# Linear attention with a ternary MLP on eight cores: output products a turn later, state scaling on GpSimd, clips moved

### What is the reference?

```python
def attn(x, Wq, Wk, Wv, Wg, Wo):          # x: 4 x 4096 x 1024, 8 heads of 128
    q, k = _l2norm(x @ Wq), _l2norm(x @ Wk)    # per head
    v = x @ Wv
    alpha = sigmoid(x @ Wg)
    def step(S, qkva):
        q_t, k_t, v_t, a_t = qkva
        S = a_t[..., None] * S + k_t[..., None] * v_t[:, :, None, :]
        return S, einsum('bhkv,bhk->bhv', S, q_t)
    return scan(step, 0, (q, k, v, alpha)) @ Wo

def bitlinear(x, w, b):                    # act_quant: 8 bits a row; weight_quant: -1, 0, 1
    return act_quant(rmsnorm(x)) @ weight_quant(w).T + b

x = layernorm(x + attn(x, ...))
x = layernorm(x + bitlinear(gelu(bitlinear(x, w1, b1)), w2, b2))   # 1024 -> 4096 -> 1024
```

### What does the change do?

Four things. `outs(u)` of TensorE, with `out_scale(u)` of VectorE, moves into the next turn, behind that turn's gate product. The four `scale_state` operations of VectorE become one operation on GpSimd over the four states, `scale_states`, with the products of decays that the additions use already (PX). The four state additions then stand in a row, ahead of the key decay. Of the clips of a unit the first is made behind the query decay of its own turn, the others in the next turn behind the scan.

```diff
--- before.py
+++ after.py
@@ -401,6 +401,7 @@
                 pool.wait_ge(dec_p, u + 1)
                 if u >= 2:
                     pool.wait_ge(st_add, pn(u - 1))
+                    pool.wait_ge(st_dec, qn(u - 1))
                 px, pp = PX[u % 2].unsqueeze(2), PP[u % 3]
                 if s:
                     last = unit(u - 1)[3] // 128 - 1
@@ -421,9 +422,21 @@
                                    NR[u % 2][:, 4:4 + np_].unsqueeze(2).broadcast_to([128, np_, 128]),
                                    ALU.mult).then_inc(val_rk)
 
+            def scale_states(u):
+                m = qn(u)
+                pool.wait_ge(dec_x, u + 1)
+                pool.wait_ge(st_add, pn(u) + 3)
+                if m:
+                    pool.wait_ge(o_mm, m)
+                pool.tensor_tensor(TS.rearrange("p (t n) -> p t n", n=128),
+                                   RS[u % 2].rearrange("p (t n) -> p t n", n=128),
+                                   PX[u % 2].unsqueeze(2).broadcast_to([128, 4, 128]), ALU.mult).then_inc(st_dec)
+
             for u in range(-1, NU):
                 if u + 1 < NU:
                     pair_product(u + 1)
+                if u >= 0 and has_q(u):
+                    scale_states(u)
                 if 0 <= u + 1 < NU:
                     scale_v(u + 1)
                     if has_q(u + 1):
@@ -554,9 +567,9 @@
                     ps_ = slice(p * 128, (p + 1) * 128)
                     pe.matmul(ps_o[:, ps_], AM[:, ps_], VS[u % 2][:, ps_], start=(p == 0), stop=False,
                               skip_group_check=True)
+                pe.wait_ge(st_dec, m + 1)
                 for p in range(4):
                     ps_ = slice(p * 128, (p + 1) * 128)
-                    pe.wait_ge(st_dec, 4 * m + p + 1)
                     mm = pe.matmul(ps_o[:, ps_], QD[m % 2][:, ps_], TS[:, ps_], start=False, stop=True,
                                    skip_group_check=True)
                 mm.then_inc(o_mm)
@@ -574,6 +587,8 @@
             for u in range(NU):
                 if u + 2 < NU:
                     gate(u + 2)
+                if u and has_q(u - 1):
+                    outs(u - 1)
                 if u >= 0 and has_q(u):
                     scores(u)
                 if u >= 0:
@@ -586,8 +601,6 @@
                     if has_q(u + 1):
                         query(u + 1)
                 norms(u + 1)
-                if has_q(u):
-                    outs(u)
                 if u == F1 or u == F2:
 
                     wi = 0 if u == F1 else 1
@@ -628,6 +641,7 @@
                     mm.then_inc(f_mm2)
 
 
+            outs(NU - 1)
             pe.wait_ge(ld_wo, 16)
             pe.wait_ge(sc_mask, NQ)
             pe.wait_ge(st_add, H8 * NTA)
@@ -916,7 +930,7 @@
                     v.wait_ge(kv_mm, u + 1)
                     v.wait_ge(dec_x, u + 1)
                 if p + 1 == n // 128:
-                    v.wait_ge(st_dec, 4 * qn(u))
+                    v.wait_ge(st_dec, qn(u))
                 if k:
                     v.wait_ge(st_add, k)
                 if s == 0 and p == 0:
@@ -924,17 +938,6 @@
                 else:
                     v.scalar_tensor_tensor(new, old, PX[u % 2][:, p:p + 1], ps_u[:, p * 128:(p + 1) * 128],
                                            ALU.mult, ALU.add).then_inc(st_add)
-
-            def scale_state(u, p):
-
-                m = qn(u)
-                old = RS[u % 2][:, p * 128:(p + 1) * 128]
-                if p == 0 and m:
-                    v.wait_ge(o_mm, m)
-                v.wait_ge(st_add, pn(u) + p)
-                before = PP[u % 3][:, p - 1, 1:2] if p else PP[(u - 1) % 3][:, unit(u - 1)[3] // 128 - 1, 1:2]
-                v.tensor_scalar(TS[:, p * 128:(p + 1) * 128], old, before, PP[u % 3][:, p, 0:1],
-                                ALU.mult, ALU.mult).then_inc(st_dec)
 
             def out_scale(u):
                 m = qn(u)
@@ -983,39 +986,33 @@
                     clamp(0)
                 mean_v(i)
             for u in range(NU):
-                jobs = tern_pieces(u - 1)[-1:] + tern_pieces(u)[:-1]
+                jobs = tern_pieces(u - 1)[1:]
                 if u == F1 or u == F2:
                     mean_sum(0 if u == F1 else 1)
                 if u == F1 + 1 or u == F2 + 1:
                     limits(0 if u == F1 + 1 else 1)
-                for i in jobs[0:1]:
-                    clip(i)
-                if u >= 0 and has_q(u):
+                if u and has_q(u - 1):
+                    out_scale(u - 1)
+                if has_q(u):
                     score_mask(u)
                 if u + 2 < NU:
                     scan(u + 2)
-                if u >= 0:
-                    for p in range(2):
-                        add_state(u, p)
-                        if has_q(u):
-                            scale_state(u, p)
-                if 0 <= u + 1 < NU:
+                for i in jobs:
+                    clip(i)
+                for p in range(unit(u)[3] // 128):
+                    add_state(u, p)
+                if u + 1 < NU:
                     key_decay(u + 1)
-                if u >= 0 and has_q(u):
-                    for p in range(2, 4):
-                        add_state(u, p)
-                        scale_state(u, p)
                 clamp(u + 1)
-                if 0 <= u + 1 < NU and has_q(u + 1):
+                if u + 1 < NU and has_q(u + 1):
                     query_decay(u + 1)
-                if u >= 0 and has_q(u):
-                    out_scale(u)
-                for i in jobs[1:]:
+                for i in tern_pieces(u)[0:1]:
                     clip(i)
                 for i in mean_pieces(u):
                     if i in MEAN_V:
                         mean_v(i)
-            for i in tern_pieces(NU - 1)[-1:]:
+            out_scale(NU - 1)
+            for i in tern_pieces(NU - 1)[1:]:
                 clip(i)
```

### Where does the old version spend its time?

How to read it: one execution, slowest core, us unless ns; L and a number is a source line. 1 busy time by engine, 2 the same in 40 slices (tenths; PEclk the granted TensorE clock), 3 DMA queues, 4 the chain that set the end, 5 groups by cost and what they waited for, 6 DMA issues and landing times.

```text
span 977.4 us, 16856 instructions; the slowest of 8 cores (967.8 to 977.4 us)
## 1 busy us (share of the span) xinstructions
PE 843.7 (86%) x4640; PEld 397.7 (41%) x4692; DVE 733.8 (75%) x1447; ACT 508.2 (52%) x854; POOL 161.0 (16%) x196
## 2 busy tenths in 40 slices
PE   2999887887887787813889999999999999999995
PEld 0444444443443444411334444444444444444442
DVE  0026877887797989933688889888898888988882
ACT  1336777877787887811345344353534445343441
POOL 2001222333333333410100000000000000000000
PEclk9999998999898999967989999999999999999999
DMA  8996897887877686494223414343443524323132
GB/s 132 168 236 197 251 241 213 210 198 207 215 232 199 210 218 198 152 227 110 48 56 76 100 52 108 75 99 71 81 108 65 109 57 95 76 64 67 29 80 86
DMA packets 147628, 132.39 MB, mean 135 GB/s; under 512 B 121680, under 2 KB 121808, under 8 KB 146640
## 3 DMA queue, kind: packets, MB, share of 16 engines
q1 hardware_dynamic: 142032, 116.09, 44.7%
q0 software_dynamic: 5504, 15.21, 10.6%
HBM read 108.72 MB, written 12.58 MB: 124 GB/s over the span
## 4 chain that ended last, share of the span: by engine, by line
PE 62%; DVE 14%; issue 10%; DMA 7%; ACT 6%; DVEq 1%; ACTq 0%; SPq 0%; POOL 0%; POOLq 0%
PE pt L624 23%; PE ps L615 22%; PE ps L605 5%; PE ps L470 4%; DVE work L925 3%; PE pt L458 3%; PE ps L458 3%; DVE tern L971 3%; DMA stg<-w1t 2%; DMA xT<-xdm 2%; DVE work L873 2%; DMA xT<-od 2%; PE ps L480 1%; DVE work L936 1%; ACT work L674 1%
## 5 line engine op out<-in xcount | busy, mean ns | idle before, releaser
L615 PE MATMUL ps<-tern,xT 128*128 128x512 fp8e4 x1024 | 229.7, 383 | 17.9 <-DMA xT<-xT 11.5
L615 PEld LDWEIGHTS ps<-tern,xT 128*128 128x128 bf16 x1024 | 100.8, 99 | 142.4 <-issue 24.5
L444 POOL TENSOR_TENSOR work<-work,stg 128x1024 f32<-128x1024 f32 x16 | 38.0, 2374 | 453.0 <-DVE work L1068 453.0
L624 PE MATMUL pt<-tern,vt 128*128 128x512 fp8e4 x512 | 111.8, 379 | 0.0
L1086 DVE SCALAR_TENSOR_TENSOR vt<-ps,scp,stg 128x512 f32<-128x512 f32 x128 | 89.7, 741 | 15.9 <-PE ps L615 15.6
L795 ACT ACTIVATE vt<-vt 128x1024 f32<-128x1024 f32 x64 | 66.0, 1053 | 32.5 <-DVE vt L1086 32.3
L470 PE MATMUL ps<-xT,wts 128*128 128x512 bf16 (+1 forms) x310 | 77.6, 397 | 2.0 <-issue 1.5
L1092 DVE TENSOR_REDUCE sct<-vt 128x1 f32<-128x1024 f32 x64 | 77.4, 1212 | 1.5 <-ACT vt L795 1.2
L952 DVE TENSOR_REDUCE wmp<-stg 128x1 f32<-128x1024 f32 x29 | 34.5, 1210 | 57.0 <-DMA stg<-w1t 57.0
L420 POOL TENSOR_TENSOR work<-vt,work 128x512 bf16<-128x512 bf16 (+1 forms) x40 | 39.9, 996 | 223.7 <-ACT work L727 217.1
L781 ACT ACTIVATE wts<-work 128x1024 f32<-128x1024 f32 x16 | 16.9, 1057 | 112.3 <-DVE work L1033 112.3
(11 more groups left out here) (127 smaller groups left out, 1349.6 us busy)
## 6 DMA issues: line engine op xcount, KB each, us to landing
stg<-w1t SPq DMA_DIRECT2D x64, 512.0 KB, 6.4
stg<-w2t SPq DMA_DIRECT2D x64, 512.0 KB, 5.4
wts<-xtm SPq DMA_DIRECT2D x16, 512.0 KB, 3.6
xT<-xdm POOLq DMA_DIRECT2D x4, 1024.0 KB, 34.6
od<-work SPq DMA_DIRECT2D x32, 128.0 KB, 5.5
out<-work SPq DMA_DIRECT2D x8, 512.0 KB, 3.0
out<-stg SPq DMA_DIRECT2D x8, 512.0 KB, 2.9
tern<-wv POOLq DMA_DIRECT2D x2, 1024.0 KB, 20.2
```

The costliest lines, as they stand in the source:

```text
L615: mm = pe.matmul(ps[s % 4][:, 0:512], N1T[t % 2][:, c * 128:(c + 1) * 128], tern[:, c * 4096 + s * 512:c * 4096 + (s + 1) * 512], start=(c ...
L624: mm = pe.matmul(ps_z[half], N2F[t % 2][bb][:, c2 % 8 * 128:(c2 % 8 + 1) * 128], tern[:, 32768 + c2 * 1024 + half * 512:32768 + c2 * 1024 ...
```

### What were the times without the change?

| | |
|---|---|
| time, median of 3 runs | 977.47 us |
| time of the profiled execution | 978.89 us |
| its span, slowest core | 977.4 us (967.8 to 977.4 over the cores) |
| busy over the span: TensorE, VectorE, ScalarE, GpSimd | 843.7, 733.8, 508.2, 161.0 us |
| 100 to 150 us: TensorE, VectorE, ScalarE, GpSimd busy; granted clock | 43.80, 41.13, 37.85, 14.14 us; 0.93 |
| 200 to 250 us: the same | 39.41, 39.78, 35.92, 17.37 us; 0.93 |
| 350 to 410 us: the same | 47.45, 55.41, 49.87, 23.94 us; 0.97 |
| chain that ended last, by engine | TensorE 62%, VectorE 14%, issue 10%, DMA 7%, ScalarE 6% |

### What did the forecast say?

The prediction took a loop through VectorE and ScalarE, with TensorE dragged along, to bound the attention stage. Wins of 5, 4 and perhaps 5 us less 3 us lost made 11 us won: 966 us, between 953 and 980.

### What happened to the run time?

Run time went down by 2.8%.

The changed kernel takes 951.18 us (median of 4 runs, 947.76 to 955.26); the ratio to the kernel before is 0.972, 95% interval 0.9672 to 0.9767, which is some 27 us less (26.3 by the two medians). Some executions of any of these kernels ran in a slower, disturbed state with a lower granted clock; they are left out of all ratios. The forecast was 966 us, from 953 to 980: the direction was right, the gain more than twice as large.

What follows compares the result with a forecast made beforehand.

Steps and rivals of the forecast that it cites:

- Earlier gates give perhaps 5 us: Attention stage: gate products that start earlier on TensorE were to win perhaps 5 us of the 11 us.
- TensorE's 28.3 us of waits: Ahead of the output products, TensorE waits 28.3 us for the scaled states; nearly all of it should go.
- ScalarE's 16.7 us for the gate: ScalarE waits 16.7 us for the late gate product; most of it should go with TensorE's waits.
- the loop through the clamp: Attention stage: scan to clamp on VectorE 3.9 us, ScalarE's work to the logarithm's end 4.0 us, then the next scan.
- The scalings, 0.6 us a unit: Four scalings of 339 ns leave VectorE; alternating with dependent additions, they free about 0.6 us of the loop, not 1.4.
- The GpSimd pass: The new state scaling on GpSimd was to cost some 1.3 us, hidden behind about 4 us of other work.
- Two in the loop were to cost 1.4 us: Second and third clips, now between scan and additions, taken at 0.7 us each; two in each of the last 13 units.
- 5 and 4 us won and 3 lost: Scalings against clips: first 9 units win 5 us, next 17 win 4 us, last 13 or so lose 3 us.
- The forecast's strongest case against: Clips cost their full 985 ns in the loop and TensorE's gain buys nothing: 987 us; slower given 0.16.

### Why was the prediction wrong in size?

**The main cause.** The win comes from the output products' move behind the next gate product. Made alone (with the output scaling) in the kernel before, it took the kernel to 952.96 us (ratio 0.9725, where the whole change has 0.972); taken out of the changed kernel, it left 973.47 us (0.9942). The other two parts cancel once the outputs are moved: on top of the moved outputs the new clip places cost some 9 us (0.9725 to 0.9818), and the scalings on GpSimd won them back (0.9818 to 0.972). The kernel before had two loops through its engines. One goes scan, additions, key decay, clamp, norms, exponential, logarithm, scan. The other goes through TensorE: key-value products, additions and scaled states, output products, then, only because TensorE works in order, the gate product, its exponential and logarithm, the turned keys, the next key-value products. The outputs are needed by nothing in the loop; ahead of the gate they tied it to the last scaled state. Behind the gate, the second loop is cut: the exponential's wait for the gate product went from 14.6 us to 0.0 in the stretch of 100 to 370 us, and over 35 turns the stretch from the clamp to the next scan fell from 168.4 to 138.8 us.

**"Earlier gates give perhaps 5 us": the step that failed.** The forecast added up its gain from terms, and for the gate products that now start earlier it had 5 us. It saw TensorE's 28.3 us of waits and ScalarE's 16.7 us for the gate and said that most would go, which is right (23.6 became 5.2 and 14.6 became 0.0 from 100 to 370 us). It still entered only 5 us: it took the loop through the clamp for the only one and TensorE as merely dragged along. The runs put this term at 22 us (outputs taken out of the change) to 27 us (outputs moved alone). That the second loop set the pace in many turns is read from the traces (the exponential waited for the gate 13 times between 100 and 370 us); that cutting it gives the time is what the runs showed. In the changed kernel the wait is as large as the loss: with the outputs put back the exponential waited 20.0 us up to 370 us, and 35 stretches from clamp to scan took 19.9 us more. In the kernel before it accounts for a little over half of the 27.0 us that the outputs moved alone won there (14.6 us up to 370 us, 16.7 up to 410). VectorE's output scaling, moved with them, no longer waited its 11.3 us for the norms ahead of clips and scan (0.9 us after); that this is the rest is an inference, and no run isolated it.

**Not the clock, mostly.** A gate product behind a standing TensorE was often slow: 12 large projection products of the kernel before took over 2.3 us between 106 and 380 us, 3 after, and the granted clock of 100 to 370 us went from 0.92 to 0.97, between the levels 1.2 and 2.4 GHz. That looked like a rival cause. With the outputs in their old place and constant products filling the wait, one product was slow instead of 10 and the clock was 0.99 instead of 0.93, but the kernel took 971.18 us against 973.47 without them. The Trainium skill, "TensorE: Matmul & The Clock Gate", section "What's actually happening", says that the clock follows how busy the engine has lately been; the traces agree (0.93 with the waits, 0.99 with them filled). But the late start of the gate product, not its clock, was the larger cost: the clock's share of the 22 us is 2.3 us as measured, and some 5 by an estimate that allows for the time that the filling itself took.

**The scalings, 0.6 us a unit: right in kind, too large.** The additions depend on each other and the scalings fitted mostly between them. From first addition to key decay it is 2.03 us with them and 1.63 without, 0.4 us, in one turn, and 2.06 and 1.66 in the median. With the scalings put back on VectorE, and all else as changed, the kernel took 960.98 us, 10 us more for 32 units; 0.6 us would be 19. The GpSimd pass took 1.04 us, not 1.3, and was mostly hidden, with 5.2 us of waits left for it. The forecast gave it about 4 us of TensorE's work to hide behind; in the turn from 229 us the query product ended just as the pass began, and the output products came 2.1 us after its start (231.35 to 233.47), behind the gate product.

**The clips: priced about right one by one.** Two in the loop were to cost 1.4 us; they took 0.68 us each and put the first addition 1.1 us later (2.34 us behind the scan's start, against 1.23 with the clips in their old places, medians), and scan to clamp did grow in the late turns. The same clips leave the stretch ahead of the scan. The forecast allowed for this by feel: 0.8 us in 13 turns would be 10 us lost, and it entered 3. Measured from scan to scan, with the clips in their old places the middle 17 turns sum to 130.8 us and with the new ones to 131.0, nothing either way; the last 11 turns are 85.0 against 91.9 us, 7 us lost. With the clips alone put back the kernel took 947.79 us (0.968, interval 0.965 to 0.971), which can't be told from the change's 0.972 (0.9672 to 0.9767). With the scalings on VectorE the pair is clearer: 0.9725 (0.970 to 0.9751) with the old places, 0.9818 (0.9792 to 0.9843) with the new. So the clips' move didn't help, and cost some 9 us there.

**By stage.** The forecast had 5 and 4 us won and 3 lost for the first, middle and last turns, apart from the gates. The turns measured shrank by 7.7 us (7 turns), 12.9 (17) and 4.4 (11). The middle was missed most, and it is nearly all in the clamp-to-scan stretch (80.5 to 68.2 us).

**The forecast's strongest case against**, 987 us, would have needed clips of 985 ns in the loop and no worth in TensorE's gain. The clips took 710 ns on average up to 370 us, against 998 before. By what ran beside them in the traces, one pass of GpSimd made them slow, the one over the squared queries (L395): before, 27 of the 46 clips up to 370 us ran beside it and took 1218 ns on average, the other 19 took 680 to 695; after, none ran beside it. Six ran beside the new pass over the states and took about 967 ns each. Beside the pass over the values alone (L421) they took 681 to 686 ns, as with GpSimd idle. The Trainium skill, "SBUF — State Buffer", section "Who interferes with whom", says that some VectorE operations and GpSimd share a port pair that one of them holds for a whole instruction. The traces agree for two of the passes, where the clip took up to 1530 ns; that the pass over the values left it at 681 to 686 ns shows that not every overlap costs VectorE.

**What stays open.** The parts don't add up: the outputs alone give 27 us, and the other two together give 6 without them (0.9942) and nothing with them. A part of this may be the stream of weights from memory. In the kernel after, ScalarE's waits for weight pieces from 60 to 430 us go with the span of the core: 1.6 and 1.2 us on the cores of 935.7 and 935.9 us, 14.3 and 16.7 on those of 951.7 and 953.7. In the kernel before they were 6.6 us on the slowest core. So on the slowest cores the faster turns now wait for weights; this was read from the traces, and no run isolated it.

### What carries over to other kernels?

An engine that works in order ties together what nothing else ties. Where an operation waits and its result is needed late, look at what stands behind it in the same queue: if that feeds the next turn, the wait is part of a loop, however idle the engine looks. So trace every loop through each engine's order before pricing a single one, and price a move by both stretches, the one that it lengthens and the one that it leaves. A part of a change that wins can also hide one that loses: here the new clip places cost about what the scalings on GpSimd won, and it took runs with different pairs of the parts to see it.

### What did the runs show of the hardware?

The granted clock fell behind several short waits of TensorE in a row. In the kernel before, from 250 to 254.9 us, in the turn with the short key product, TensorE stood still for 0.77, 0.53, 0.30, 0.63, 0.25 and 0.24 us with short work between; the gate product behind took 3.19 us (at 254.90, granted clock 0.50) instead of about 1.9. Constant products in the wait ahead of the output products kept the clock at 0.99, at almost no gain in time. A pass of GpSimd over 128x512 elements with the factors broadcast took 1.04 us in f32, as much as a plain one of that size (1035 ns for L395 in the same kernel). The VectorE clip of 128x1024 elements took 1218 ns on average beside the GpSimd pass L395 and 680 to 695 otherwise, while beside the pass L421 alone it was not longer. Four additions of 128x128 that depend on each other took 1.66 us to the next operation, and 2.06 with four independent scalings of 339 ns between them, so a scaling in between cost 0.1 us.
